# A block-sparse attention with experts on eight cores: first stage reordered, halo work moved behind the last maximum, value bias added inside the threshold search

**Trace summary.** The page is one execution under the profiler, slowest core; times in us unless marked ns, Lnnn a source line. Parts: engine busy times, 40 slices in busy tenths (PEclk is TensorE's granted clock), DMA queues, the critical chain, the costliest instruction groups (busy, mean ns, idle before and its releaser), DMA issues. The chain is left out here.

```text
span 617.2 us, 12219 instructions; the slowest of 8 cores (611.9 to 617.2 us)
## 1 busy us (share of the span) xinstructions
PE 550.6 (89%) x4579; PEld 217.1 (35%) x4579; DVE 493.1 (80%) x835; ACT 400.7 (65%) x779; POOL 164.9 (27%) x224
## 2 busy tenths in 40 slices
PE   1877777899989999999999999999947999899993
PEld 0422441122323233233232323223224566466552
DVE  2488878999989999999999999993047787886555
ACT  1433110189878989899999899897956788242222
POOL 8233007201220222012201221011023677422221
PEclk9989886589989999999999999999979899999998
DMA  8421931036456347745685557740050000001000
GB/s 212 118 101 69 133 64 33 9 59 94 81 80 109 66 73 122 112 81 99 101 124 84 98 87 113 98 80 27 1 173 1 1 2 1 0 2 35 1 0 34
DMA packets 33136, 42.87 MB, mean 69 GB/s; under 512 B 8051, under 2 KB 23669, under 8 KB 32950
## 3 DMA queue, kind: packets, MB, share of 16 engines
q1 hardware_dynamic: 32438, 41.46, 36.8%
q10 hardware_dynamic: 640, 0.64, 0.5%
HBM read 33.02 MB, written 6.56 MB: 64 GB/s over the span
## 5 line engine op out<-in xcount | busy, mean ns | idle before, releaser
L909 DVE TENSOR_REDUCE mx<-s 128x1 f32<-128x1024 f32 x256 | 299.0, 1218 | 8.7 <-PE s L1033 6.4
L887 ACT ACTIVATE pt<-s 128x512 f32<-128x512 f32 x512 | 272.6, 600 | 38.2 <-PE s L1049 35.8
L1033 PE MATMUL s<-ka,qa 64*128 64x512 f16 x512 | 168.6, 405 | 8.5 <-DVE mx L909 5.4
L1075 PE MATMUL acc<-pt,v 128*32 128x256 f32 x2048 | 164.9, 394 | 0.9
L1049 PE MATMUL s<-qa,ka 64*128 64x512 f16 x512 | 161.5, 387 | 1.0 <-issue 0.3
L1075 PEld LDWEIGHTS acc<-pt,v 128*32 128x32 f32 x2048 | 41.0, 108 | 99.4 <-ACT pt L887 58.2
L1049 PEld LDWEIGHTS s<-qa,ka 64*128 64x128 f16 x512 | 36.6, 93 | 106.8 <-ACT pt L887 81.3
L816 POOL TENSOR_TENSOR mb<-mfull,down 128x8 f16<-128x8 f32 x16 | 3.2, 202 | 228.3 <-DVE mfull L913 228.3
L1368 ACT ACTIVATE sg<-gu 128x512 f32<-128x512 f32 x32 | 19.1, 597 | 61.1 <-PE gu L1651 58.9
L1305 POOL TENSOR_TENSOR h_lo<-hh,h_hi 128x512 f16<-128x512 f32 x32 | 37.1, 1161 | 71.3 <-ACT h_hi L1356 71.3
L1524 DVE TENSOR_TENSOR hh<-sg,gu 128x512 f32<-128x512 f32 x32 | 22.0, 686 | 38.2 <-issue 32.6
(11 more groups left out here) (268 smaller groups left out, 608.5 us busy)
## 6 DMA issues: line engine op xcount, KB each, us to landing
qa<-s_q SPq DMA_DIRECT2D x96, 128.0 KB, 4.3
ka<-s_k SPq DMA_DIRECT2D x96, 64.0 KB, 4.7
qa<-em SPq DMA_DIRECT2D x134, 16.0 KB, 1.8
gu_w<-in_xt SPq DMA_DIRECT2D x4, 512.0 KB, 9.6
s_k<-parts SPq DMA_DIRECT2D x8, 256.0 KB, 2.2
s_wide<-em SPq DMA_DIRECT2D x15, 128.0 KB, 5.0
qa<-s_wide SPq DMA_DIRECT2D x30, 64.0 KB, 4.4
gu_w<-in_gate SPq DMA_DIRECT2D x15, 128.0 KB, 4.1
```

The costliest lines, as they stand in the source:

```text
L887: nc.scalar.activation(pt[:, tile % PTS], s2[:, entry % RINGS], ACT.Exp, scale=1.0 / SCORE_UNIT).then_inc(s2_free, 1)
L909: nc.vector.reduce_max(mx[:, h % TINY, tq, half:half + 1], s1[:, entry % 2].rearrange("p a k -> p (a k)"), AX_X).then_inc(s1_free, 1)
L1033: mm = nc.tensor.matmul(s1[:, entry % 2, w % 2], qa[0:ROWS, h % 2, kc, tq * P:(tq + 1) * P], ka[0:ROWS, h % 2, kc * CHUNK:(kc + 1) * CHUNK ...
L1075: last = nc.tensor.matmul(acc[i * VW:(i + 1) * VW, h % 2], v[:, h, k], probs, start=(k == 0), stop=(k == KT - 1))
```

**Old kernel.**

- time, median of 3: 617.69 us (616.85 to 637.15)
- profiled execution: 619.02 us
- its span on the slowest core: 617.2 us
- spans of the 8 cores: 611.9 to 617.2 us
- granted TensorE clock, mean of a core: 0.948 to 0.954
- TensorE, VectorE, ScalarE, GpSimd busy: 89%, 80%, 65%, 27%

**Task.**

```python
# per head: L = 2048, BLK = 32, n = 64 blocks, NUM_BLOCK = 256, SCALE = 0.25
Qh, Kh, Vh = Qb.mean(2), Kb.mean(2), Vb.mean(2)
low = einsum('bnd,bmd->bnm', Qh, Kh) * SCALE
row_max = low.max(-1, keepdims=True)
norm = low - row_max + band * 5000.0
top_vals, idx = top_k(norm.reshape(Bm, n * n), NUM_BLOCK)
hi_mask = norm >= top_vals[:, -1]
hi = einsum('bnqd,bnkd->bnqk', Qs, Ks) * SCALE     # chosen blocks only
max_vals = per query row, maximum of hi over its chosen blocks
attn = exp(hi - max_vals)
low_attn = exp(low - row_max - 10000.0 * hi_mask) * BLK
out = (hi_out * hi_corr + low_out * low_corr) / (hi_norm * hi_corr + low_norm * low_corr + 1e-6)
x = layernorm(x + attention(x))                    # V = x @ Wv.T + bv
# top 2 of 16 experts (the last passes x through), and a shared branch whose
# gate is a causal convolution over 3 tokens: silu(conv(x)) * (x @ up) @ down
x = layernorm(x + ffn(x))
```

**Patch.** Loading: the last chunk of `xt` comes as two halves, each with a semaphore and a block sum of its own. First stage: two products instead of four run ahead of the block sums' matmuls; the block values and the own maxima leave the list of fillers and run ahead of the search, and all later fillers come two counts earlier. Search: the last arithmetic is restated, with four small operations placed inside mantissa steps 2 to 4, and three instead of seven around the last count; the mask is formed with one 128x512 operation less and scaled when it is copied out. Value bias: GpSimd adds it in `prepare`, as each pair of value tiles is packed, instead of at the start of `attend`, and TensorE's wait for it in the first head goes. Halo: mask, maximum, gather, spread, exponential and turn move from heads 4 and 5 to steps 0 to 16 behind the last maximum, and the products and what follows to steps 20 to 29. The loads of the halo's rows move from heads 0 to 2 to heads 2 to 7, those of `xin` from heads 4 to 11 to heads 8 to 15.

```diff
--- before.py
+++ after.py
@@ -129,7 +129,7 @@
         ps_m = ctx.enter_context(nc.psum_tensor("ps_m", [P, 2, CHUNK], F32))
 
         w_in, wv_in, small_in, search_in = sem("w_in"), sem("wv_in"), sem("small_in"), sem("search_in")
-        xt_in = [sem(f"xt_in{k}") for k in range(KCH)]
+        xt_in = [sem(f"xt_in{k}") for k in range(KCH + 1)]
         xq_in = [sem(f"xq_in{k}") for k in range(QCH)]
         bias_ready, blocks_summed = (sem(n) for n in ("bias_ready", "blocks_summed"))
         means_ready, means_copied, qbd_ready, lows_ready, norm_ready = (
@@ -155,7 +155,7 @@
         EXPONENTS = (127, 64, 32, 16, 8, 4, 2, 1)
         MANTISSA = 23
         COUNTS = 2 + len(EXPONENTS) + MANTISSA
-        EARLY, AFTER_MEANS, BEFORE_SEARCH = 4, 6, 8
+        EARLY, AFTER_MEANS, BEFORE_SEARCH = 2, 6, 8
         TIES = COUNTS
         own_max_at = ps_v[:, 0, 0:QT * HEADS]
         halo_at = ps_v[:, 1, 0:HALVES * HALO]
@@ -164,8 +164,10 @@
         with nc.Block() as block:
             @block.sync
             def _(sp):
-                for k in range(KCH):
+                for k in range(KCH - 1):
                     sp.dma_start(xt[:, k], t["xt"][k]).then_inc(xt_in[k], 16)
+                for a in range(HALVES):
+                    sp.dma_start(xt[:, KCH - 1, a], t["xt"][KCH - 1][:, a]).then_inc(xt_in[KCH - 1 + a], 16)
                 sp.dma_start(search[:], t["search"]).then_inc(search_in, 16)
                 sp.dma_start(wv[:], t["wv"]).then_inc(wv_in, 16)
                 sp.dma_start(bv_all[:], t["bv"].to_broadcast([P, D])).then_inc(wv_in, 16)
@@ -249,6 +251,11 @@
                         halo_bd[:, oh], small[:, C_HEAD + oh * HEADS:C_HEAD + (oh + 1) * HEADS].unsqueeze(1).to_broadcast([P, HALO, HEADS]),
                         halo_q[:, oh].unsqueeze(2).to_broadcast([P, HALO, HEADS]), ALU.mult).then_inc(halo_bd_ready, 1)
 
+                for j in range(KT):
+                    pool.wait_ge(v_packed, j // 2 + 1)
+                    values = v[:, :, j, 0:HD]
+                    nc.gpsimd.tensor_tensor(values, values, bv_all[:].rearrange("p (h d) -> p h d", h=HEADS), ALU.add).then_inc(v_biased, 1)
+                pool.wait_ge(v_biased, 2 + KT)
                 pool.wait_ge(halo_bd_ready, HALVES)
 
             @block.scalar
@@ -325,10 +332,14 @@
 
             @block.vector
             def _(dve):
-                for k in range(KCH):
+                for k in range(KCH - 1):
                     dve.wait_ge(xt_in[k], 16)
                     nc.vector.reduce_sum(xsum[:, :, k * KT:(k + 1) * KT],
                                          xt[:, k].rearrange("p a (n t) -> p a n t", t=BLK), AX_X).then_inc(blocks_summed, 1)
+                for a in range(HALVES):
+                    dve.wait_ge(xt_in[KCH - 1 + a], 16)
+                    nc.vector.reduce_sum(xsum[:, a, (KCH - 1) * KT:], xt[:, KCH - 1, a].rearrange("p (n t) -> p n t", t=BLK),
+                                         AX_X).then_inc(blocks_summed, 1)
 
 
                 dve.wait_ge(means_copied, 1)
@@ -352,7 +363,7 @@
                     ins.then_inc(sel, 1)
                     dve.wait_ge(sel, steps[0])
 
-                T, U, SG, POS, V, C, K0, TH, NEED, F, VM, ULP = (st[:, i:i + 1] for i in range(12))
+                T, U, SG, POS, V, C, K0, TH, NEED, F, VM, ULP, NEXT, MORE, STEP, LAST = (st[:, i:i + 1] for i in range(16))
                 CNT, NGE, NEQ = (cnt[:, i:i + 1] for i in range(3))
                 dve.wait_ge(lows_ready, 1)
                 low3 = ps_m[:, 1].rearrange("n (q k) -> n q k", k=NBLK)
@@ -403,37 +414,41 @@
                     if j == 1:
                         step(nc.vector.tensor_scalar(T, T, F, None, ALU.mult))
                         step(nc.vector.tensor_scalar(U, T, SG, None, ALU.mult))
+                    if j == 2:
+
+                        step(nc.vector.tensor_scalar(ULP, U, 2.0 ** -MANTISSA, None, ALU.mult))
+                        step(nc.vector.tensor_scalar(NEXT, ULP, K0, None, ALU.mult))
+                    if j == 3:
+                        step(nc.vector.tensor_scalar(MORE, K0, -1.0, POS, ALU.add, ALU.mult))
+                        step(nc.vector.tensor_scalar(MORE, MORE, 1.0, None, ALU.add))
+                    if j == 4:
+                        step(nc.vector.tensor_scalar(STEP, ULP, MORE, None, ALU.mult))
                     if j < MANTISSA:
                         step(nc.vector.tensor_scalar(VM, U, -(2.0 ** -(j + 1)), V, ALU.mult, ALU.add))
                         step(nc.vector.tensor_scalar(C, total(), ENOUGH, U, ALU.is_ge, ALU.mult))
                         step(nc.vector.tensor_scalar(V, C, 2.0 ** -j, VM, ALU.mult, ALU.add))
 
 
-                step(nc.vector.tensor_scalar(ULP, U, 2.0 ** -MANTISSA, None, ALU.mult))
-                step(nc.vector.tensor_scalar(C, total(), ENOUGH, POS, ALU.is_ge, ALU.subtract))
-                step(nc.vector.scalar_tensor_tensor(T, C, ULP, V, ALU.mult, ALU.add))
-                step(nc.vector.scalar_tensor_tensor(V, K0, T, POS, ALU.mult, ALU.mult))
-                step(nc.vector.scalar_tensor_tensor(T, ULP, K0, T, ALU.mult, ALU.subtract))
-                step(nc.vector.tensor_scalar(F, POS, -1.0, None, ALU.add))
-                step(nc.vector.scalar_tensor_tensor(TH, T, F, V, ALU.mult, ALU.add))
+                step(nc.vector.tensor_scalar(LAST, V, MORE, NEXT, ALU.mult, ALU.subtract))
+                step(nc.vector.tensor_scalar(C, total(), ENOUGH, STEP, ALU.is_ge, ALU.mult))
+                step(nc.vector.tensor_tensor(TH, C, LAST, ALU.add))
 
 
                 nc.vector.tensor_scalar(ge[:], norm[:], TH, 0.0, ALU.is_ge, ALU.add, accum_out=NGE)
                 nc.vector.tensor_scalar(work[:], norm[:], TH, 0.0, ALU.is_equal, ALU.add, accum_out=NEQ).then_inc(counted, 1)
                 dve.wait_ge(counted, COUNTS + 1)
-                nc.vector.tensor_tensor_scan(tie_rank[:], work[:], work[:], 0.0, ALU.add, ALU.max)
-                step(nc.vector.tensor_scalar(norm[:], norm[:], TH, -MASK_Q, ALU.is_le, ALU.mult))
+                step(nc.vector.tensor_tensor_scan(tie_rank[:], work[:], work[:], 0.0, ALU.add, ALU.max))
                 dve.wait_ge(totalled, COUNTS + 1)
                 step(nc.vector.tensor_scalar(NEED, totals[:, TIES:TIES + 1], -1.0, float(PAIRS), ALU.mult, ALU.add))
                 step(nc.vector.tensor_tensor(NEED, NEED, totals[:, TIES + 1:TIES + 2], ALU.add))
                 step(nc.vector.tensor_tensor(NEED, NEED, totals[:, TIES + 2:TIES + 3], ALU.subtract))
-                step(nc.vector.scalar_tensor_tensor(work[:], tie_rank[:], NEED, work[:], ALU.is_le, ALU.mult))
-                nc.vector.scalar_tensor_tensor(maskb[:], work[:], MASK_Q, norm[:], ALU.mult, ALU.add).then_inc(masks_ready, 1)
+                step(nc.vector.scalar_tensor_tensor(work[:], tie_rank[:], NEED, work[:], ALU.is_gt, ALU.mult))
+                nc.vector.scalar_tensor_tensor(maskb[:], ge[:], -1.0, work[:], ALU.add, ALU.subtract).then_inc(masks_ready, 1)
 
                 dve.wait_ge(low_copied, 1)
                 nc.vector.scalar_tensor_tensor(low[:], ge[:], -BIG, low[:], ALU.mult, ALU.add).then_inc(low_masked, 1)
                 dve.wait_ge(mt_ready, 1)
-                nc.vector.tensor_copy(mt[:].rearrange("p n b -> p (n b)"), mask_at_ps).then_inc(mt_done, 1)
+                nc.vector.tensor_scalar(mt[:].rearrange("p n b -> p (n b)"), mask_at_ps, MASK_Q, None, ALU.mult).then_inc(mt_done, 1)
                 dve.wait_ge(mt_done, 1)
                 nc.vector.tensor_copy(em[:, 0].rearrange("p (b t) -> p b t", t=BLK),
                                       mt[:, 0].unsqueeze(2).to_broadcast([P, CB, BLK])).then_inc(expanded, 1)
@@ -449,6 +464,8 @@
                     which, cc, oh = UNITS[n]
                     if a == 0:
                         pe.wait_ge((xt_in if which == "k" else xq_in)[cc], 16)
+                        if which == "k" and cc == KCH - 1:
+                            pe.wait_ge(xt_in[KCH], 16)
                         if n >= 4:
                             pe.wait_ge(x_ready, n - 3)
                     w, x = (wk, xt) if which == "k" else (wq, xq)
@@ -457,10 +474,29 @@
                     if a == HALVES - 1:
                         mm.then_inc(qk_ready, 1)
 
+                def block_values():
+
+                    pe.wait_ge(wv_in, 16 * 2)
+                    for i in range(2):
+                        out = ps_m[i * NBLK:(i + 1) * NBLK, 0, 0:D]
+                        for a in range(HALVES):
+                            last = nc.tensor.matmul(out, xsum[:, a], wv[:, a], start=(a == 0), stop=(a == HALVES - 1))
+                    last.then_inc(vlow_ready, 1)
+
+                def own_maxima():
+
+                    pe.wait_ge(rm_widened, 1)
+                    for tq in range(QT):
+                        wide = rm_wide[:, tq % 2 * (NBLK // SEG // 2):(tq % 2 + 1) * (NBLK // SEG // 2)].rearrange("p q t -> p (q t)")
+                        c, s2 = divmod(tq // 2, 2)
```

(118 more changed lines are left out.)

**Estimate beforehand.** VectorE's search bounds the stretch before the loop, TensorE the loop, TensorE and ScalarE alternating the tail. Gains of 3.4 us ahead and 5.4 net from the halo move sum to 8.8, giving 608.8 us, range 604 to 613.5.

**Outcome.** New time over old: 0.9921, so faster.

The changed kernel takes 0.9921 of the time before, 95% interval 0.9900 to 0.9943: about 612.8 us after 617.7, a gain of 4.9 us (3.5 to 6.2). Its profiled execution took 612.11 us (619.02 before), with spans of 606.5 to 610.3 us over the cores (611.9 to 617.2 before). In some executions of either kernel the cores of one die run at a lower granted clock and end some 20 us later; the ratio leaves these out and rests on three executions of the changed kernel.

A forecast was written before the change was run, and what follows sets the result against it.

The forecast's parts named there:

- Halo work in the loop: Attention loop: halo work costs 7.7 us there, twelve head periods of 244.85 us against twelve of the last, 237.1.
- All of it leaves the loop: Attention loop: the whole 7.7 us of halo work goes; net gain 5.4 us after an estimated 2.3 in the tail.
- Ahead of the loop: Search and what surrounds it, before the attention loop: savings there sum to 3.4 us.
- TensorE's lateness behind the masks: After the search: the 1.8 us from masks ready to first mask matmul should vanish with value tiles two places earlier.
- From the start of the last count to the threshold: End of the search: four small operations fall away behind the last count, 0.25 us apart, saving 1.0 us.
- the earlier loads and sums: Before the search: earlier last half-chunk and reordered block values hardly move the block scores; 0.4 us allowed.
- The small operations inside the search: Mantissa steps of the search: four new small operations there give back 0.3 us of the saving.
- The dropped 128x512 pass: Forming the masks after the search: one pass of under 0.69 us goes, saving say 0.5 us.
- no slowdown from the additions: Search: GpSimd's value additions run beside VectorE's scalar steps and are expected not to slow them.
- The tail: Tail of the loop: TensorE's gather, spread and turn and ScalarE's two exponentials for the halo cost an estimated 2.3 us.
- The way to the other side: Search and tail: GpSimd slows counts, halo chain stalls TensorE, clock falls; 9 us and more, about 619; over 2% slower 0.03.

**Why the prediction was right in its time and wrong in its sizes.**

The forecast was 608.8 us, within 604 to 613.5; the kernel takes 612.8. It gains 4.9 us of the 8.8 forecast. The kernel became faster by less than 2%, and its time lies inside the range, by 0.7 us; the sum behind it was 3.9 us too large. That the range held is in part luck: 0.9 us of the gain came from the experts, where nothing was changed, and the tail's cost had been set 0.8 us too high. The figure of 4.9 us rests on three executions. Two kernels that differ from the changed one only in where some inputs are loaded, or in 44 unused one-column matmuls, have nearly its stages and took 0.9965 and 0.9954 of the time before in eight and seven executions, so the gain may be nearer 3 us.

The main cause of the measured gain is that the work for the halo (the attention of the two tokens ahead of a core's own) left the attention loop. With that work and the loads of its rows and of the inputs `xin` put back, and all else of the change in place, the kernel took 0.998 of the time before, against 0.992 with them moved; its loop was 4.7 us longer and its tail 1.5 us shorter. With the loads of `xin` alone put back the loop kept its length, 300.4 us beside 300.3, so the 4.7 us are the halo's. By the medians of eight cores, the two heads that had held the halo's mask and its turn went from 23.5 and 21.5 us to 19.8, 5.4 us together, and the tail took 1.5 us for the same work. The rest of the gain, 2.7 us, comes ahead of the loop.

**Halo work in the loop, forecast 7.7 us: measured 5.4 on most cores.** The 7.7 was read from the slowest core of the kernel before, as all that twelve head periods took beyond twelve of the last one. Of it 7.0 us stand in the two heads with halo work (25.1 and 21.5 us beside 19.8); most of the rest is in another head, at 20.2 us long without any. On that core VectorE's wait of 1.73 us for the halo's rows and the mask of 1.58 us left TensorE idle for 2.31 us; its granted clock then fell to half for 3.4 us, and the masked head took 25.1 us. On six of the eight cores VectorE waited 0.99 to 1.34 us, the mask took 0.69 us, TensorE idled 0.68 to 1.02 us, the clock didn't fall in that head and it took 23.2 to 23.6. With the halo work one head later in the kernel before, the rows had landed, the mask took 0.68 us and the masked head 22.1 on every core: so 1.4 us of the usual core's cost came from the wait, and 2.3 are the work itself. The step that failed is taking one core's loss for every core's.

**"All of it leaves the loop": this left out what the move would put in its place, 2.2 us.** Two other heads grew, by 1.2 and 1.0 us (from 19.8 and 19.9 to 21.0 and 20.9 by medians), while one that had been 0.6 too long became normal. The cause is where TensorE's instructions are loaded. The kernel before has 36 loads of 16 KB, one for 254 of TensorE's instructions; when one begins between 0.2 and 2.0 us after a head's shift is subtracted, SyncE's eight issues of that shift take longer (5.85 instead of 4.94 us in the head after which the period was 21.4), and TensorE's second pass, which waits for the first of these transfers, stands still for 1.58 us. Over eight kernels and all their cores this met 108 heads, and their periods were 20.1 to 21.5 us; 651 heads without such a load took 19.6 to 20.2. Removing 14 pairs of weight load and matmul from the middle of the loop, and 16 waits from its first head, moved every later load against the tiles. The runs that show it: with the halo move alone the kernel took 0.9999 of the time before, 4.4 of its 5.4 us eaten by three such heads (+0.8, +1.4, +0.7 us) and the tail (+1.5), and the last 1.0 us inside the noise of the ratio. With 28 unused matmuls of one column ahead of the loop, a long head (21.0 us) went back to 19.8 and two normal ones went to 20.4 and 20.1, those where the loads now began at 0.3 and -0.2 us. With 44 of them the same long head was 19.8, and two others, normal until then, went to 21.1 and 20.4, which had not been foreseen: where the loads would fall could be reckoned only roughly. Moving the loads of the inputs in SyncE's order instead left the long heads where they were, at 21.2 us. The Trainium skill, "Runtime: NRT & Kernel Launch", section "Instruction fetch mechanics", has instructions fetched in 16 KiB blocks of 256, at a cost that is "mostly hidden". The block agrees with the 254 per load here; the cost does not stay hidden. It falls on the engine that issues transfers beside the load, and through it on the tiles that wait for them: 0.3 to 1.7 us a time. How a load holds up SyncE's issue no run here shows.

**Ahead of the loop, forecast 3.4 us: 2.7.** TensorE's lateness behind the masks, 1.8 us in the forecast, shrank by 1.6 (from 1.79 to 0.15 us). From the start of the last count to the threshold it was 2.5 us and is 1.5, the 1.0 less of the forecast. The search starts 0.3 us earlier, of the 0.4 allowed for the earlier loads and sums. The small operations inside the search, five of them and not four, lengthen it by 0.1 to 0.2 us, where 0.3 had been given back. The dropped 128x512 pass, forecast as 0.5 us, gave 0.1: before it had begun under the end of the scan (86.52, the scan ending at 86.60), and the scan now takes 1.48 us instead of 1.22, while two of GpSimd's additions beside it take 2.35 us instead of 1.39, the time of the two before them. This is the one place where "no slowdown from the additions" failed; the 33 counts themselves, 746 ns each in both kernels, and the search of 53.9 us after 53.8 bear out the rest of it. The Trainium skill, "SBUF — State Buffer", section "Who interferes with whom", says that a VectorE instruction with two inputs in SBUF contends with a GpSimd instruction that reads SBUF, and that one with a single input outside of the two-port modes doesn't. By that rule the scan, with two inputs, would slow and the counts wouldn't: the trace agrees. The start of the kernel also varies between executions: the first maximum comes at 92.1 to 93.3 us (medians of the cores) in the five profiled kernels with the changed first stage and at 94.8 to 95.4 in the three without, so that 2.2 us is the mean gain of all of them and 2.7 that of one pair.

**A cost that the forecast did not have: the clock.** With the fillers gone from behind the search, TensorE idles 1.64 us before the mask matmuls, and the half clock that lasts into the first head begins sooner, at 89.8 us instead of 96.5 on core 4. Busy time and granted clock (after the comma: PE, PEld, DVE, ACT, POOL, then PEclk, DMA share, GB/s) around the end of the first stage and in the first heads, before the change:

```profile
90.00:97.00 7.00, 4.03 (x64) 2.37 (x56) 2.83 (x6) 0.60 (x1) 2.48 (x8) 0.96 0.21 70
97.00:118.00 21.00, 18.58 (x44) 2.71 (x44) 20.63 (x20) 0.81 (x2) 11.21 (x19) 0.50 0.06 20
118.00:124.00 6.00, 5.25 (x17) 0.99 (x16) 6.00 (x6) 2.44 (x5) 2.16 (x4) 0.50 0.08 20
124.00:130.00 6.00, 6.00 (x51) 1.22 (x48) 4.99 (x5) 3.93 (x8) 0.00 (x0) 0.73 0.81 124
```

and with the change:

```profile
90.00:97.00 7.00, 4.51 (x15) 1.14 (x14) 4.53 (x7) 0.00 (x0) 1.51 (x6) 0.50 0.14 40
97.00:118.00 21.00, 18.46 (x44) 2.67 (x44) 20.62 (x19) 0.81 (x2) 3.54 (x7) 0.50 0.05 14
118.00:124.00 6.00, 5.82 (x29) 1.17 (x32) 5.24 (x5) 3.59 (x7) 0.00 (x0) 0.50 0.35 74
124.00:130.00 6.00, 6.00 (x52) 1.27 (x56) 4.67 (x4) 4.13 (x9) 0.00 (x0) 0.72 0.70 86
```

A granted clock of 0.50 is 1.2 GHz, 1.00 is 2.4. In the first head both kernels run at half clock, and there VectorE's maxima set the pace, so nothing is lost (18.9 us in both). When the second pass joins, TensorE sets the pace, 2.6 us sooner than before, but full clock comes back in the same stretch, 124 to 130 us. So the head period behind it grows from 20.3 to 21.0. The cores bear this out, in both kernels alike: where the half clock ended 11.3 us after head 0's finished maximum, the period behind it was 19.8 to 19.9 us; at 12.2 to 12.6 us it was 20.2 to 20.4, at 13.5 to 13.9 it was 20.8 to 21.0, and at 14.9 to 15.0 it was 21.4 to 21.5. The last 32 matmuls that spread the masks take 2.12 us instead of 1.84, as the clock falls inside them. The runs with the changed first stage have a median of 20.8 to 21.0 there and those without it 20.3, so the cost comes with the first stage and not with the halo. That the idle gap caused the early fall was not tested by itself.

**The tail, forecast +2.3 us: +1.5.** The work that was moved there cost less than estimated. The mask ran at once on a free VectorE, in 0.68 us.

**The experts, forecast unchanged: 0.9 us shorter by the median of the cores.** Nothing there was changed. Cores whose clock falls once more near 475 us take 160.9 to 161.8 us, the others 159.2 to 159.5; four cores had that fall in the profile before and two in the one after. Whether the change has a part in it is open; it is a noise of 2 us on single cores that the slowest core's time picks up.

**The way to the other side** (GpSimd slowing the counts, or the halo's chain stalling TensorE in the tail until its clock fell) did not come: the counts kept their 746 ns and no core's clock fell in the tail.

Added up by medians: -2.7 ahead of the loop, -3.1 in it (-5.4 halo, +2.2 for two newly stalled heads, -0.6 for one no longer stalled, +0.7 for the clock), +1.5 in the tail, -0.9 in the experts: -5.2, beside 4.9 measured.

**What to carry to other kernels.**

Work that leaves an engine's program in the middle of a long unrolled loop can move every later instruction load against the work, as it did here; look for heads or tiles that grow elsewhere before believing a part's gain, and compare the period of each turn of the loop, not the total. A saving read from the slowest core holds for that core: read the same stretch on all cores, and count what a clock fall added to it apart. And a change judged part by part can show nothing for a part that saves 5 us, when what it disturbs is worth as much.

**What the runs showed of the hardware that was not expected.**

- A load of 16 KB of TensorE's instructions that meets SyncE issuing eight small transfers makes their issues take longer, 5.3 to 5.9 us instead of 4.9 in the heads shown; a head of the loop that waits for them becomes 0.3 to 1.7 us longer (108 heads with a load begun 0.2 to 2.0 us behind the subtraction). Loads that begin 0.3 us and more ahead of the subtraction, or 3.3 us and more behind it, cost nothing; from 2.1 to 2.2 us some heads were long and some were not. A load of 8 KB at 1.7 us, with no larger one near, came with a head of 20.4 instead of 19.8 us.
- A two-input VectorE operation, the mask, took 1.54 and 1.58 us on the two cores where it met GpSimd's subtraction, and 0.69 on the six where it ended before; the scan took 1.48 beside GpSimd's additions and 1.22 without them.
- TensorE's granted clock fell for 3.4 us after an idle time of 2.31 us in mid loop, on core 4, and not on six cores that idled 0.68 to 1.02 us at the same place. The longer idle time and the fall together added 1.6 us to the head, beside the median of all cores.
- TensorE's clock, fallen 6.7 us earlier than before on core 4, did not come back earlier: it stayed at half for 37.5 us, after 30.7 (37.5 or 34.1 us on all cores, after 30.7 on seven of eight).
